# A fused attention and mixture-of-experts layer: seam, first bodies and weight refills re-ordered

### What does this kernel compute?

```python
x = x + tanh(g_xattn) * xattn(layernorm(x), ctx, ctx, ...)
# ffn, on layernorm(x), flattened to N = 2048 rows of C = 256:
logits = relu(x @ rw1 + rb1) @ rw2 + rb2            # rw1: 256 x 1024, rw2: 1024 x 8
vals, ids = top_k(logits, 2); probs = softmax(vals)
pos  = cumsum(one_hot(ids)) - 1                     # place of a token in its expert's list
disp = zeros((8, 1024, C)).at[ids, pos].add(x)      # rows sorted by expert
h  = relu(disp @ ew1[e] + eb1[e])                   # ew1: 8 x 256 x 1024
eo = h @ ew2[e] + eb2[e]                            # ew2: 8 x 1024 x 256
out = x + tanh(g_ffn) * sum over the two of eo[ids, pos] * probs
```

### What does the change do?

In the bodies: the split of the router's weights is done before body 0, not in body 1; two pairs' copies of v move from bodies 0 and 1 to bodies 1 and 2. At the seam: `slot_i` and `meta` get two buffers, each with a semaphore; the prefix of the last pairs comes one body earlier; the second-layer low part of expert 0 is computed after the schedule; TensorE gets 40 + 16 products whose results nobody reads, between the counts and the first tile. In the expert stage: the sync engine issues the refills, one for each layer; VectorE and ScalarE split at the end of a tile; rows are gathered four tiles ahead, not two.

```diff
+AHEAD = 4
+IDLE_MM = 40
+IDLE_MM_R = 16
-        slot_i = sb("slot_i", [P, 4], I32)
-        meta = sb("meta", [P, 4, 2], I32)
+        slot_i = sb("slot_i", [P, 2, 4], I32)
+        meta = sb("meta", [P, 2, 4, 2], I32)
...
 sync engine
-            sp.wait_ge(w2l_ready, 1)
-            load_weights(sp, 2, 0)
+            load_weights(sp, 2, 0, (0,))
...
+            def refill(i, part):
+                e = sp.value_load(sched_e[0:1, bass.ds(i, 1)], min_val=0, max_val=NE - 5)
+                sp.wait_ge((w1l_ready, w2l_ready)[part], e + 3)
+                load_weights(sp, e + 4, e % 2, (part,))
...
+                    if left is None or u + AHEAD < left:
+                        for_gather(i + AHEAD, (u + AHEAD) % UB, j + (u + AHEAD) // UB)
+                    for_scatter(i, u, j)
...
+                    if before_code is not None:
+                        with sp.If(before_code >= 2 * NE):
+                            refill(i - 1, 1)
+                    with sp.If(code >= 2 * NE):
+                        refill(i, 0)
...
 TensorE
-                if has(j - 4):
+                if has(j - 4) and j <= PAIRS:
                     prefix(j - 4)
...
-                hidden(j - 2, 0, 1, 2, 3)
+                hidden(j - 2, 0, 1, 2)
+                if has(j - 3) and j >= PAIRS:
+                    prefix(j - 3)
+                hidden(j - 2, 3)
...
             pe.matmul(CNT, tri[:, 1, :], before[:, 0, :], start=True, stop=True).then_inc(cnt_done, 1)
+            for q in range(IDLE_MM):
+                pe.matmul(ps[:, 6, :].rearrange("p (a n) -> p a n", a=2), tri[:, 1, :],
+                          tri[:].rearrange("p a n -> p (a n)").unsqueeze(1).broadcast_to([P, 2, 2 * P]),
+                          start=True, stop=True)
+            pe.wait_ge(w1h_ready, 1)
+            for q in range(IDLE_MM_R):
+                n = P if q % 8 < 4 else 2 * P
+                pe.matmul(ps[:, 6, 0:n], w1h[:, 0, 0, q % 8 * P:q % 8 * P + P], w1h[:, 0, 1, 0:n], start=True, stop=True)
...
 VectorE
-                reached(ve, slots_sent, 64 * p)
+                reached(ve, slots_sent[p % 2], 64 * (p // 2))
...
-                    rest_of_rw1()
...
+                if j == PAIRS + 1:
+                    rest_of_w1(0, 0)
                 if has(j - 3):
                     shares(j - 3)
-                if j == PAIRS + 1:
-                    rest_of_w1(0, 0)
-                if j == PAIRS + 2:
-                    rest_of_w2(0, 0)
...
             gate_curves()
+            rest_of_rw1()
...
                     if not (last and u == UB - 1):
                         rest_of_x(i + 1)
                     if before_code is not None:
-                        with ve.If(before_code >= NE):
-                            rest_of_w1(before_code % NE + 2, place_of(before_code + 2))
-                    if older_code is not None:
-                        with ve.If(older_code >= NE):
-                            rest_of_w2(older_code % NE + 2, place_of(older_code + 2))
-                    if before_code is not None:
                         bias_y(i - 1, before_code % NE)
                     bias_h(i, code % NE)
                     rest_of_h(i)
-                    older_code, before_code = before_code, code
-
+                    if before_code is not None:
+                        with ve.If(before_code >= NE):
+                            rest_of_w2(before_code % NE + 2, place_of(before_code + 2))
+                    with ve.If(code >= NE):
+                        rest_of_w1(code % NE + 2, place_of(code + 2))
+                    before_code = code
+
+            rest_of_w2(0, 0)
             ve.wait_ge(b2_in, 16)
             rest_of_w1(1, 1)
...
 ScalarE
-                if j == 1:
-                    split_rw1()
+                if j in (1, 2):
+                    copy_v(2 + 2 * j)
+                    copy_v(3 + 2 * j)
...
-                if j < 2:
-                    copy_v(4 + 2 * j)
-                    copy_v(5 + 2 * j)
                 relus(j - 2, 2, 3)
                 if j == PAIRS:
                     split_off(0, 0, 0)
-                if j == PAIRS + 1:
+                if j == PAIRS + 2:
                     split_off(1, 0, 0)
...
             copy_v(3)
+            split_rw1()
             decay(0, 0)
...
-                    if before_code is not None:
-                        with act.If(before_code >= NE):
-
-                            split_off(1, before_code % NE + 2, place_of(before_code + 2))
-                    if older_code is not None:
-                        with act.If(older_code >= 2 * NE):
-
-                            refill(i - 2)
                     with act.If(code >= NE):
 
                         split_off(0, code % NE + 2, place_of(code + 2))
...
                     relu_h(i)
-                    older_code, before_code = before_code, code
+                    with act.If(code >= NE):
+
+                        split_off(1, code % NE + 2, place_of(code + 2))
...
 GpSimd
-                    if not (last and u >= UB - 2):
-                        gather(i + 2, (u + 2) % UB, j + (u + 2) // UB)
+                    if left is None or u + AHEAD < left:
+                        gather(i + AHEAD, (u + AHEAD) % UB, j + (u + AHEAD) // UB)
...
-            gather(0, 0, 0)
-            gather(1, 1, 0)
+            for i in range(AHEAD):
+                gather(i, i % UB, i // UB)
```

More of the change, by code:

```diff
@@ L303, in build @@
         tables_init = sem("tables_init")
-        raw_in = sem("raw_in")
+        raw_in = [sem(f"raw_in{part}") for part in range(2)]
         b2_in = sem("b2_in")
@@ L370, in build @@
         slots_ready = sem("slots_ready")
-        slots_sent = sem("slots_sent")
+        slots_sent = [sem(f"slots_sent{q}") for q in range(2)]
         cnt_done = sem("cnt_done")
@@ L410, in place_of, with load_weights @@
             return code % NE % WS
[L412 to L416, removed]
+        def load_weights(eng, e, place, parts=(0, 1)):
+            for part in parts:
+                if not (isinstance(e, int) and e == 0):
+                    eng.wait_ge(raw_in[part], 16 * e)
+                src, n = ((ew1, KC), (ew2, KH))[part]
                 rows = w_raw[:, bass.ds(place, 1), part, :].rearrange("p a n -> p (a n)")
-                n = (KC, KH)[part]
                 eng.dma_start(rows.rearrange("p (k n) -> p k n", k=n),
-                              src[bass.ds(e, 1), :, :].rearrange("a (k p) n -> p (a k) n", p=P)).then_inc(raw_in, 16)
+                              src[bass.ds(e, 1), :, :].rearrange("a (k p) n -> p (a k) n", p=P)).then_inc(raw_in[part], 16)
         def raw_weights(place, part):
@@ L507, in _ @@
             sp.wait_ge(w1l_ready, 1)
-            sp.wait_ge(w2l_ready, 1)
-            load_weights(sp, 2, 0)
-            sp.wait_ge(slots_sent, 16 * 4 * PAIRS)
+            load_weights(sp, 2, 0, (0,))
+            for q in range(2):
+                sp.wait_ge(slots_sent[q], 16 * 4 * PAIRS // 2)
             sp.dma_start(meta_g[:, 0, :], meta_tab[0:P, :]).then_inc(metag_in[0], 16)
@@ L527, in for_scatter, with tile_body @@
                 load()
-            def tile_body(j, last):
-                for u in range(UB):
-                    if not (last and u >= UB - 2):
-                        for_gather(UB * j + u + 2, (u + 2) % UB, j + (u + 2) // UB)
-                    for_scatter(UB * j + u, u, j)
-            for_gather(1, 1, 0)
[L536 to L542, removed]
+            def refill(i, part):
+                e = sp.value_load(sched_e[0:1, bass.ds(i, 1)], min_val=0, max_val=NE - 5)
+                sp.wait_ge((w1l_ready, w2l_ready)[part], e + 3)
+                load_weights(sp, e + 4, e % 2, (part,))
+            def tile_body(j, first, left):
+                before_code = None if first else tile_code(sp, UB * j - 1)
+                for u in range(UB):
+                    i = UB * j + u
+                    code = tile_code(sp, i)
+                    if left is None or u + AHEAD < left:
+                        for_gather(i + AHEAD, (u + AHEAD) % UB, j + (u + AHEAD) // UB)
+                    for_scatter(i, u, j)
+                    if first and u == 0:
+                        for part, ready in enumerate((w1l_ready, w2l_ready)):
+                            sp.wait_ge(ready, 2)
+                            load_weights(sp, 3, 1, (part,))
+                    if before_code is not None:
[4 more added lines that the diff above has]
+                    before_code = code
+            for_gather(1, 1, 0)
+            for_gather(2, 2, 0)
+            sp.wait_ge(w2l_ready, 1)
+            load_weights(sp, 2, 0, (1,))
+            for_gather(3, 0, 1)
+            tile_body(0, True, None)
+            with sp.Fori(1, TILES // UB - 2) as j:
+                tile_body(j, False, None)
+            tile_body(TILES // UB - 2, False, 2 * UB)
+            tile_body(TILES // UB - 1, False, UB)
             for u in range(UB):
@@ L1008, in place @@
```

(36 more changed lines are left out.)

### Where does the old version spend its time?

The page is one execution under the profiler, slowest core; times in us unless marked ns, Lnnn a source line. Parts: engine busy times, 40 slices in busy tenths (PEclk is TensorE's granted clock), DMA queues, the critical chain, the costliest instruction groups (busy, mean ns, idle before and its releaser), DMA issues.

```text
span 507.1 us, 12091 instructions
## 1 busy us (share of the span) xinstructions
PE 435.9 (86%) x3150; PEld 388.4 (77%) x3151; DVE 291.8 (58%) x672; ACT 251.5 (50%) x501; POOL 212.6 (42%) x257
## 2 busy tenths in 40 slices
PE   3988889997998840599997999989899999999970
PEld 2768888887987630388987899888799999999970
DVE  2822585886778567266477455655855555544440
ACT  2454757675675560073582444637634443444430
POOL 1201354377566533513542544245344444444321
PEclk9997669897899985599998999999989999999986
DMA  8702232752314505337226622263122222222210
GB/s 247 239 6 85 84 124 84 290 88 83 125 45 160 173 2 166 107 103 209 44 31 197 196 44 35 36 181 67 21 42 42 34 34 37 41 42 42 32 22 10
DMA packets 44366, 46.29 MB, mean 91 GB/s; under 512 B 16704, under 2 KB 38848, under 8 KB 44208
## 3 DMA queue, kind: packets, MB, share of 16 engines
q1 hardware_dynamic: 30576, 27.27, 18.0%
q0 software_dynamic: 8512, 10.26, 12.0%
q10 hardware_dynamic: 5248, 8.39, 4.8%
HBM read 36.24 MB, written 9.73 MB: 91 GB/s over the span
## 4 chain that ended last, share of the span: by engine, by line
PE 71%; DVE 7%; issue 5%; DMA 5%; ACT 5%; POOL 2%; ACTq 1%; POOLq 0%; DVEq 0%; SPq 0%
PE ps L792 22%; PE ps L772 19%; PE ps L636 9%; PE ps L781 6%; PE ps L612 4%; DMA meta_tab<-meta,slot_i 3%; PE ps L587 2%; ACT d_sb L1199 2%; PE ps L761 1%; POOL meta_tab L1407 1%; DVE w2l L924 1%; PE ps L562 1%; PE ps L597 1%; DMA pairs<-in_x_dram 1%; PE ps L647 1%
## 5 line engine op out<-in xcount | busy, mean ns | idle before, releaser
L435 POOL TENSOR_TENSOR spare<-half 128x1 f32<-128x1 f32 x100 | 40.0, 400 | 177.5 <-ACT pairs L1339 127.4
L792 PE MATMUL ps<-w2h,hTh 128*128 x312 | 93.2, 299 | 10.8 <-DVE hTl L1135 10.7
L792 PE MATMUL ps<-w2h,hTl 128*128 x312 | 90.2, 289 | 0.0
L792 PE MATMUL ps<-w2l,hTh 128*128 x312 | 90.2, 289 | 0.0
L1449 POOL DMA_INDIRECT out_dram<-pairs,meta_s x39 | 63.7, 1634 | 26.7 <-POOL spare L435 21.8
L792 PEld LDWEIGHTS ps<-w2h,hTh 128*128 128x128 f32 x312 | 61.5, 197 | 13.5 <-issue 13.3
L1339 ACT ACTIVATE pairs<-pairs,meta_s 128x256 f32<-128x256 f32 x39 | 19.9, 510 | 94.2 <-DVE pairs L1141 73.8
L792 PEld LDWEIGHTS ps<-w2l,hTh 128*128 128x128 f32 x312 | 60.9, 195 | 0.0
L792 PEld LDWEIGHTS ps<-w2h,hTl 128*128 128x128 f32 x312 | 60.6, 194 | 0.0
L1326 ACT ACTIVATE pairs<-ps 128x1024 f32<-128x1024 f32 x39 | 40.0, 1025 | 38.5 <-PE ps L772 21.3
L1126 DVE TENSOR_TENSOR pairs<-ps,b 128x512 f32<-128x512 f32 x78 | 50.1, 684 | 13.9 <-PE ps L781 13.9
(11 more groups left out here) (168 smaller groups left out, 863.8 us busy)
## 6 DMA issues: line engine op xcount, KB each, us to landing
pairs<-in_L_ffn_ew_dram SPq DMA_DIRECT2D x8, 1024.0 KB
pairs<-in_L_ffn_ew_dram ACTq DMA_DIRECT2D x8, 1024.0 KB
m_bc<-m_dram SPq DMA_DIRECT2D x14, 512.0 KB, 3.6
pairs<-in_ctx_dram SPq DMA_DIRECT2D x8, 256.0 KB, 6.0
pairs<-in_x_dram SPq DMA_DIRECT2D x8, 256.0 KB, 6.2
out_dram<-xr SPq DMA_DIRECT2D x8, 256.0 KB, 2.5
xf_tab<-xf SPq DMA_DIRECT2D x8, 256.0 KB, 3.5
hbuf<-in_L_ffn_rw_dram SPq DMA_DIRECT2D x1, 1024.0 KB
```

The lines of the kernel that those rows point to most:

```text
L435: step.inc(pool.tensor_tensor(spare[:], half[:, 0:1], half[:, 0:1], ALU.add))
L792: ins = pe.matmul(YP, t[:, m, :], w[:, bass.ds(place_of(code), 1), m, :].rearrange("p a n -> p (a n)"), start=first, stop=last)
```

### How long did it take before?

| | |
|---|---|
| median of 3 runs | 505.9 us (505.61 to 506.85) |
| time of the profiled execution | 508.92 us |
| its span | 507.1 us |
| TensorE busy | 435.9 us (86%) |
| VectorE busy | 291.8 us (58%) |
| ScalarE busy | 251.5 us (50%) |
| GpSimd busy | 212.6 us (42%) |
| mean granted clock of TensorE | 0.914 |
| share of TensorE in the chain that ended last | 71% |

### What happened to the run time?

Change in run time: -4.5%.

| | before | after |
|---|---|---|
| median of 10 runs, same chip | 505.77 us | 483.43 us |
| ratio of the two, 95% interval | | 0.9554 (0.9505 to 0.9602) |
| time of the profiled execution | 508.92 us | 481.01 us |
| its span | 507.1 us | 479.2 us |
| TensorE busy | 435.9 us (86%) | 431.2 us (90%) |

The work is the same to 0.1 us on VectorE and ScalarE; what fell is waiting, and the time that products take. Which chip the first comparison ran on is not recorded.

What follows compares the result with a forecast made beforehand. The prediction took a chain of small steps to bound the seam and TensorE the expert stage. From 505.9 us it took 7 for the seam, 9 for the expert stage and 1 for first bodies: 488.9, predicted 489, range 481 to 498.

Steps and rivals of the forecast that it cites:

- the expert stage: Tile products: 8 of TensorE's 10.7 us of waits for the low part of h return, plus 1 us; 9 us in all.
- the bodies: First bodies: the router weights' split fits into an earlier gap of ScalarE; put at 1 us, called unsure.
- the clock's part of the seam: Before the first tile: extra products might bring TensorE's clock back from 0.50, gaining 2.7 us in its first layer.
- 1 us of clock: Tile products: 1 us gained because TensorE's clock was 0.97 in a stretch with waits for the low part of h.
- The gathers four tiles ahead: Tile products: fetching rows earlier gives nothing, since TensorE does not wait for gathers after the first.
- The first half: Seam, path to last pair's slots: 2.28 us of weights' low part and 2.09 us of buffer wait go, 4.2 us nearly whole.
- The second half: Seam, first tile's first layer: 5.50 us against 2.82 later; extra products restoring the clock would gain 2.7 us.
- The 4.2 us: Seam: VectorE's weights work and buffer wait removed, gained nearly whole as nothing else stands between them and the gather.
- The mis-sized term: First bodies: splitting the router's weights in an earlier ScalarE gap, put at 1 us.
- The other side: Tile ends: 12 splits each delay the next tile's h or x by 2.28 us, 27 in all; 515 us; slower 0.04.

### Why was the prediction right, and where its steps missed?

The forecast was 489 us with 481 to 498; the kernel took 483.43 us, a ratio of 0.955 where 0.967 was forecast. Direction and range held. The terms held less well than the sum: the expert stage came near its own, the bodies gave several times theirs, the clock's part of the seam gave nothing to speak of, and a gain that no term had came from the place of operands in memory. That the misses went in both directions, and left the sum within 5.5 us, is in part luck.

**The main cause: the order of VectorE's work in the expert stage.** Step: of 10.7 us that TensorE waits for the low part of h, which VectorE makes behind its splits of weights, 8 come back, and 1 us of clock. Right in its mechanism. With the expert stage's changes alone the kernel took 0.9799 (0.9723 to 0.9874) of its time, and from the first to the last second-layer product 265.1 us, not 275.1: 10.0 us where 9 were forecast. With VectorE's old order put back into that kernel it took 1.0021 and 277.0 us, and TensorE waited 14.7 us for the low part of h, not 3.7.

With the whole change the stage became 13.7 us shorter. The waits for the low part of h fell by 8.1 us, to 2.6, and two new ones for the low part of x took 2.9 us of that back. So from the first second-layer product to the end of the span TensorE was idle for 22.4 us before (286.99 less 264.57 busy) and for 17.3 us after (273.27 less 255.98), 5.1 us less. The clock gave more than the 1 us forecast: behind two waits, of 2.73 and 1.93 us, a group of 24 second-layer products took 4.46 and 4.63 us where 2.88 is the median (3.3 us), and the changed kernel has neither; only the very last group is at half clock in both. This part is in some measure chance: in the kernel with the first bodies changed alone the same two waits, again 2.73 and 1.93 us, had the full clock behind them. And every tile became 0.09 us shorter, 3.5 us in 39 tiles, for a reason that the prediction did not have (see the place of operands). The other 1.8 us are not assigned.

The gathers four tiles ahead were said to be worth nothing, and nothing was seen of them in the stage. The new order of gathers and refills may have a price at the seam, though, which is told there.

**The place of operands in memory.** No step of the prediction. Declaring two small tiles twice as large, with nothing else changed, moved the operands of the tile products by 32 bytes and gave 0.9887 (0.9832 to 0.9941). The two causes add up over all eleven profiled executions: the stage took 275.1 to 277.0 us with old order and old place (three), 265.1 with the new order alone (one), 271.5 and 271.7 with the new place alone (two), and 260.0 to 261.9 with both (five). Two buffers for the slots, which bring the same shift, gave 0.9824 (0.9737 to 0.9912) alone; the two intervals overlap, so this shift can be most of what that edit measured, and how much the buffers add is not shown by the ratios.

**Seam.** Step: 4.2 us from two pieces on the way to the last pair's slots, a low part of weights and a wait for the one buffer, and 2.7 us from the clock, 7 us in all. The first half held: from the last logits to the end of the slots 8.9 us became 4.6, and with two buffers alone it took 6.8, so the wait and the moved weights gave 2.1 and 2.2 us. In other executions the wait is longer: with one buffer it was 2.09, 2.25, 5.70 and 5.78 us in four kernels, while the changed kernel, with and without its extra products, took 4.59 us for the whole way in each of five.

The second half failed, and it is the step to blame: the extra products were put between counts and first tile without asking when they end. They ended 2.49 us before the first rows; the clock, 1.00 until then, was 0.50 as the tile began, and its first layer took 5.40 us. With 20 products more in that gap it took 3.06 us. The Trainium skill, "TensorE: Matmul & The Clock Gate", Part 1, states that the slow clock of 1.2 GHz is the state at rest and that activity releases 2.4 GHz; the traces agree, with 0.50 after the gap and 1.00 where it is filled. Without any extra products the kernel took 0.9428 of the time of before, with them 0.9385, on one chip and with overlapping intervals.

The 4.2 us were to arrive nearly whole, as nothing else stood between the slots and the gather. They did not. From the end of the slots to the first transpose the seam became longer, 15.9 us against 14.8, since the table's write, 4.28 us, and the first gather, 3.47 us, took longer than the 3.83 and 2.89 us of before. For the gather the traces name a companion: the changed kernel issues a weight refill of 1 MB beside it. Without one the first gather took 2.88 to 2.96 us in four executions, with one issued 0.67 to 0.70 us behind it 3.40 to 3.70 us in five, and with one 0.11 and 0.34 us behind it 6.25 and 5.64 us. The refill was not moved alone, so this is a coincidence in eleven traces and no experiment. In sum the seam lost 3.3 us in the two profiles compared. It varies: 36.1 to 40.4 us in four kernels with one buffer, 32.8 and 34.6 us in two executions of the changed one.

**Bodies.** Step: 1 us, since the split fits into an earlier gap of ScalarE. The mis-sized term: 10.7 us in the profiled execution, and 0.9879 (0.9828 to 0.9930), 6 us, with the first bodies' new order alone. What a clock of 0.50 at 55 to 60 us did not say is what it hung on: the decay of pair 1 stood behind copies of v that waited for TensorE, and a 1.90 us split. By the scores of body 3 the changed kernel was 3.7 us ahead. That part repeats: from the second scores of body 0 to there it took 31.7 to 33.8 us in four executions with the old order and 27.5 to 30.0 us in six with the new.

Another 4.4 us came in body 5, where VectorE had waited 3.18 us for the buffer of the table's writes, TensorE 2.25 us for VectorE, and the clock read 0.50 from 120 to 126 us. That gain is only partly the change's: with the two buffers alone ScalarE was idle for 4.7 us at the same place in its profiled execution, and the rest of body 5 took 15.1 us, where before took 13.3. In two profiled executions of the whole change it took 8.9 and 11.9 us. The last 2.5 us lie behind body 5 and are not assigned. Over all executions the bodies took 136.8 to 139.6 us with nothing of the bodies changed (three) and 129.0 to 133.1 us with all of it (five), so 10.7 us is the upper end and not the rule.

**The other side.** That each of 12 splits at a tile's end would hold back the next tile by its whole 2.28 us was wrong: two waits, of 1.42 and 1.51 us, each behind a tile with two splits, are what the trace has of it.

**What stays open.** The parts alone, two buffers 0.9824, first bodies 0.9879 and expert stage 0.9799, multiply to 0.951; the whole is 0.9385 (0.9308 to 0.9461) on one of these chips. The difference is about 6 us. Some 3.5 of them may be the wait for the one buffer: with the expert stage changed alone it had grown to 5.70 us, a loss that the whole, with two buffers, cannot have. Why it had grown is not shown. The rest would have to come from what was not run alone: the 2.28 us of weights moved off the seam, the prefix one body earlier, ScalarE's later splits. With three intervals of half a per cent to nearly one each, all of it can also be chance.

### What carries over to other kernels?

An engine that is idle for 40% of the time can still set the pace: look at what stands ahead of the one piece that the busiest engine waits for, and put work that nobody needs soon behind it. Products that are to keep TensorE's clock up have to reach to the moment when the real ones begin, so find in the trace when the awaited data land, and how much that varies (2.49 and 5.65 us behind the last extra product in two executions of one kernel). Look at what else is issued beside the one transfer that everything waits for. When a declaration changes size, compare the duration of untouched instructions before and after, since a ratio can come from a shift of memory and not from the edit.

### What did the runs show of the hardware?

- fp32r products got faster by 1.4 to 1.7% when their stationary operands moved from 32 bytes past a multiple of 64 to a multiple of 64 bytes: 24 products of 128x128 by 256 from 2.88 to 2.83 us, 12 of 128x128 by 512 from 2.80 to 2.76 us, with plain float32 transposes of 0.87 us unchanged.
- Behind an idle gap of TensorE of 2.49 us in the changed kernel the granted clock was 0.50, where it had been 1.00. The length of a gap alone does not tell what follows it. Behind waits of 2.73 and 1.93 us the kernel before had 0.50, and a group of products at 1.6 times its usual duration; the kernel with the first bodies changed alone had 1.00 behind the same two waits. With VectorE's old order put back, a wait of 3.25 us had 1.00 behind it and one of 3.26 us had 0.50.
- The gather of the first 128 rows took 2.88 to 2.96 us with no weight refill beside it (four executions), 3.40 to 3.70 us with 1 MB issued 0.67 to 0.70 us behind it (five), 5.64 us with it 0.34 us behind and 6.25 us with it 0.11 us behind.
- The kernel before took 505.8 us in the first comparison and 511 to 515 us in the later ones, on three chips, while the changed one took 483.4 and 480.8 us. The ratio of the same two kernels moved from 0.955 to 0.9385, with intervals that do not overlap. That another chip is the reason is likely and not shown.
